# Expert stage of a fused tokenizer, attention and expert kernel: when the next expert's weights are reduced, scaled and split, and where GpSimd spreads their maximum

## The chip, the cores and the metric

The program runs on one core of a Trainium2 chip. The metric is the device time of one execution in microseconds (us). Three executions of the kernel before took 5543.83, 5550.59 and 5569.91 us; their median is 5550.59 us.

## What is computed

The reference tokenizes images, joins them with text tokens (14592 tokens of 192 features), applies a quantized attention and then a feed-forward layer with a shared part and 16 experts. Each expert takes the 1824 tokens with its highest scores. The change touches the experts alone:

```python
topk_score, topk_ids = jax.lax.top_k(scores.T, capacity)      # 16 experts x 1824 tokens
xg = x[topk_ids]
gate = jax.nn.silu(jnp.einsum('ecd,efd->ecf', xg, Wg))        # f = 768, d = 192
up = jnp.einsum('ecd,efd->ecf', xg, Wu)
out = jnp.einsum('ecf,edf->ecd', gate * up, Wd)
out = out * topk_score[..., None]
y = jnp.zeros((n, d), x.dtype).at[topk_ids.reshape(-1)].add(out.reshape(-1, d))
```

## The kernel before

Nine phases follow one another; the last, `expert_phase`, takes about the last 1300 us. It goes through the 16 experts in order, each in four chunks of 456 tokens (`NCHUNK` = 4, `WIDE` = 456, four groups of 114), 64 chunks in all. Chunk n belongs to expert n // 4, and its place in the expert, 0 to 3, is called q. Here e is an expert's number, so its chunks are 4e to 4e+3. The products are made in 16-bit floats in two parts (hi and lo) of every operand, so that weights have to be scaled by a power of two and split before use.

**TensorE** (`step`, from L2204) runs, for f = 0 to 5, `gate_up` of the new chunk (ten matmuls, L2183 to L2188), and behind f = 1 to 4 `down` of the old chunk, one group of 114 tokens each (18 matmuls, L2200 to L2202). Behind f = 3 it transposes the tokens of the chunk after the new one (`transpose_x`, L2167 and L2170), which needs them gathered. At f = 0 of an expert's first chunk `gate_up` waits for `w_split`, the expert's split weights. At each f it waits for `gated`, VectorE's gate of two positions before.

**ScalarE** makes the silu (L2240), one sixth of the coming expert's hi parts (`high_weights`, L2233), the hi part of x (L2224), and scales the output of `down` into `ex_o` (`scale_out`, L2249); for that it waits for `o_free`, the landed scatter of the chunk two before.

**VectorE** makes at each f the gate product and its two parts (`gate`, L2348, L2351, L2353), at f = 4 the lo part of x (L2334), and the work for the coming expert, spread over the chunks of the current one: three maxima (`max_weights`, L2287) at q = 0, f = 1, 3, 5; the power of two (`lift_weights`, L2296 to L2307) at q = 1, f = 5; six parts of the split (`low_weights`, L2326) at q = 2 and q = 3, f = 1, 3, 5. The sixth part increments `w_split`.

**SyncE** (L2085 to L2095) loads an expert's weights (2.1 MB in seven DMAs) into one of two sets of buffers when `w_split` says that the set has been split.

**GpSimd** has one queue, written out in `step(i, k)` (L2126 to L2143), one call for each chunk n: at q = 0 first `spread_max` (L2109: the maximum over the partitions, which `lift_weights` waits for), then four gathers of chunk n+3 (L2114), then a wait for `o_ready` and four scatters of chunk n into the output with addition (L2122), then a wait until these have landed:

```python
pool.wait_ge(o_ready, CH * n + CH + 2)
pool.sem_inc(pool_turn, 1)
scatter_add(k)

pool.wait_ge(added[k % 2], CH * 16 * (LOCAL // 2 * i + k // 2 + 1))
pool.sem_inc(o_free, 1)
```

Two scatters may not be in flight at once, since two chunks can add to the same token. Ahead of the gathers for an expert's first chunk `take_slots` (L2102) copies the list of tokens.

Of the kernel before, what the change touches and what calls it, by code (L numbers as in the profile page):

```python
# [1776 lines left out]
NCHUNK = HIS // CH  # L1777
# [218 lines left out]

X_LIFT, W_LIFT, H_LIFT = 2.0 ** 11, 2.0 ** 14, 2.0 ** -3
EXPONENT = 0x7F800000


def expert_phase(kit, x2_d, wg_t, wu_t, wd_t, out_d):
# [6 lines left out]
    with ExitStack() as ctx:  # L2008
# [43 lines left out]
        def after(i, k, d):  # L2052

            return (i + (k + d) // LOCAL, (k + d) % LOCAL)

        def exists(i, k):

            return not (type(i) is int and i >= EXPERTS // 2)
# [19 lines left out]
        def coming(i, k):  # L2078

            x = k // NCHUNK  # L2080
            return (i + x, 1 - x) if exists(i + x, 0) else None
# [15 lines left out]
        @block.gpsimd  # L2097
        def _(pool):
            def take_slots(i, x):

                one = kit.slots[:].rearrange("p (i x) h -> p x i h", x=2)[:, x, bass.ds(i, 1)].rearrange("p i h -> p (i h)")
                nc.gpsimd.tensor_copy(idx[x][:], one).then_inc(idx_ready, 1)  # L2102
                pool.wait_ge(idx_ready, 2 * i + x + 1)
                pool.sem_inc(pool_turn, 1)

            def spread_max(i, x):
                pool.wait_ge(max_ready, 2 * i + x + 1)
                pool.sem_inc(pool_turn, 1)
                nc.gpsimd.partition_all_reduce(wall[:], wmax[:], 128, RMAX).then_inc(max_all, 1)  # L2109

            def gather(k):
                x, q = divmod(k, NCHUNK)
                for j in range(CH):
                    nc.gpsimd.indirect_dma_start(  # L2114
                        out=xg[k % LANES][:, j], out_offset=None, in_=x2_d,
                        in_offset=bass.IndirectOffsetOnAxis(ap=idx[x][:, q * CH + j:q * CH + j + 1], axis=0))\
                        .then_inc(x_in[k % LANES], 16)

            def scatter_add(k):
                x, q = divmod(k, NCHUNK)  # L2120
                for j in range(CH):
                    nc.gpsimd.indirect_dma_start(  # L2122
                        out=out_d, out_offset=bass.IndirectOffsetOnAxis(ap=idx[x][:, q * CH + j:q * CH + j + 1], axis=0),
                        in_=o[k % 2][:, j], in_offset=None, compute_op=ALU.add).then_inc(added[k % 2], 16)

            def step(i, k):  # L2126
                n = LOCAL * i + k
                if k % NCHUNK == 0 and coming(i, k) is not None:
                    spread_max(*coming(i, k))
                ahead = after(i, k, 3)  # L2130
                if exists(*ahead):
                    if ahead[1] % NCHUNK == 0:
                        take_slots(ahead[0], ahead[1] // NCHUNK)
                    pool.wait_ge(t_ready, n + 1)
                    pool.wait_ge(sc_ready, n + 1)
                    pool.sem_inc(pool_turn, 1)
                    gather(ahead[1])
                pool.wait_ge(o_ready, CH * n + CH + 2)
                pool.sem_inc(pool_turn, 1)
                scatter_add(k)  # L2140

                pool.wait_ge(added[k % 2], CH * 16 * (LOCAL // 2 * i + k // 2 + 1))
                pool.sem_inc(o_free, 1)  # L2143

            spread_max(0, 0)
            take_slots(0, 0)
            for k in range(3):
                gather(k)
            with pool.Fori(0, EXPERTS // 2 - 1) as i:
                for k in range(LOCAL):  # L2150
                    step(i, k)
            for k in range(LOCAL):
                step(EXPERTS // 2 - 1, k)
# [64 lines left out]
        @block.scalar  # L2218
        def _(act):
            act.sem_inc(o_ready, 2)  # L2220

            def high_x(i, k):
                act.wait_ge(t_ready, LOCAL * i + k + 1 + 1)
                act.activation(xh[k % 2][:], t_ps[:, :, 0:WIDE], ACT.Copy, scale=X_LIFT).then_inc(x_hi, 1)  # L2224

            def high_weights(i, x, part):
                if part == 0:
                    act.wait_ge(lifted, 2 * i + x + 1)
                    act.wait_ge(down_ready, CH * NCHUNK * (2 * i + x - 1) + 1)
                t, raw, hi = ((0, wgr, wgh), (1, wur, wuh), (2, wdr, wdh))[part // 2]  # L2230
                size = FT // 2 if t == 2 else 1
                cut = slice(part % 2 * size, part % 2 * size + size)
                act.activation(hi[x][:, cut], raw[x][:, cut], ACT.Copy, scale=lift[x][:, t:t + 1]).then_inc(w_hi, 1)  # L2233

            def silu(i, k, f):
                n = LOCAL * i + k
                b, x = f % 2, k // NCHUNK
                act.wait_ge(gu_ready, FT * n + f + 1)
                act.wait_ge(gated, FT * n + f + 1)
                act.activation(g[b][:], g_ps[b][:, 0:WIDE], ACT.Silu, scale=unit[x][:, 0:1]).then_inc(silu_ready, 1)  # L2240

            def scale_out(i, k, j):
                n = LOCAL * i + k
                s = k % 2
                act.wait_ge(down_ready, CH * n + j + 1 + 1)
                if j == 0:
                    act.wait_ge(sc_ready, n + 1 + 1)
                    act.wait_ge(o_free, n + 1)
                act.activation(o[s][:, j], o_ps[:, j % 2, j // 2 * D:j // 2 * D + D], ACT.Copy,  # L2249
                               scale=sc[k % LANES][:, j:j + 1]).then_inc(o_ready, 1)  # L2250

            def step(new, old, far):
                for f in range(FT):
                    if f == 4 and far is not None:
                        high_x(*far)
                    if new is not None:
                        silu(*new, f)
                        if new[1] % NCHUNK >= 2 and f % 2 and coming(*new) is not None:
                            high_weights(*coming(*new), 3 * (new[1] % 2) + f // 2)
                    if 1 <= f <= CH and old is not None:  # L2260
                        scale_out(*old, f - 1)

            for part in range(6):
                t, raw, hi = ((0, wgr, wgh), (1, wur, wuh), (2, wdr, wdh))[part // 2]
                if part == 0:
                    act.wait_ge(lifted, 1)
                size = FT // 2 if t == 2 else 1
                cut = slice(part % 2 * size, part % 2 * size + size)
                act.activation(hi[0][:, cut], raw[0][:, cut], ACT.Copy, scale=lift[0][:, t:t + 1]).then_inc(w_hi, 1)
            high_x(0, 0)  # L2270
            step((0, 0), None, (0, 1))
            turn(act, step)

        @block.vector
        def _(v):
# [6 lines left out]
            def max_weights(i, x, t):  # L2282

                raw = (wgr, wur, wdr)[t]
                if t == 0:
                    v.wait_ge(w_in[x], 112 * i + 112)
                ins = v.tensor_reduce(wmax[:, t:t + 1], raw[x][:], AX.XY, ALU.max, apply_absolute_value=True)  # L2287
                if t == 2:
                    ins.then_inc(max_ready, 1)

            def lift_weights(i, x):
# [5 lines left out]
                v.drain()  # L2297
                v.tensor_scalar(power[x][:].bitcast(I32), wall[:].bitcast(I32), EXPONENT, None, ALU.bitwise_and)
                v.drain()
# [55 lines left out]
            def step(new, old, far):  # L2355
                for f in range(FT):
                    if f == 4 and far is not None:
                        low_x(*far)
                    if new is not None:
                        gate(*new, f)  # L2360
                        prep = coming(*new)
                        if f % 2 and prep is not None:
                            q = new[1] % NCHUNK
                            if q == 0:
                                max_weights(*prep, f // 2)
                            elif q == 1 and f == 5:
                                lift_weights(*prep)
                            elif q >= 2:
                                low_weights(*prep, 3 * (q % 2) + f // 2)

            for t in range(3):
                max_weights(0, 0, t)
# [1 line left out]
            for part in range(6):  # L2374
                low_weights(0, 0, part)
            low_x(0, 0)
            step((0, 0), None, (0, 1))
            turn(v, step)


# [78 lines left out]
```

## Time and profile before

| what | us |
|---|---|
| median of three executions (lowest, highest) | 5550.59 (5543.83, 5569.91) |
| the profiled execution, its own time | 5547.36 |
| its span, first to last instruction | 5545.5 |
| stretch 4242 to 5500 us of the span (most of the expert stage): TensorE busy | 1190.23 of 1258 |
| the same stretch: VectorE busy | 920.41 |
| the same stretch: GpSimd busy | 770.43 |
| the same stretch: ScalarE busy | 474.46 |

Busy time counts an engine's compute instructions and, on GpSimd, the time in which it writes the descriptors of its DMAs. A DMA's flight is not in it, nor is a wait for it. Matmuls are pipelined, so that TensorE's busy time is not that of TensorE at its peak.

### The profile page before, as it was taken

How to read it: one execution, taken by the hardware profiler on the slowest of the kernel's cores; microseconds unless marked ns; L12 is line 12 of the kernel's file. 1: busy time of each engine (PE TensorE's matmuls, PEld its weight loads, DVE VectorE, ACT ScalarE, POOL GpSimd, SP SyncE). 2: the span in 40 equal slices, each digit the busy share in tenths (PEclk: the TensorE clock that was granted, in tenths of full speed). 3: DMA queues.
4: the chain of work that ended last, by engine and by line, in shares of the span. 5: the costliest groups of instructions: out<-in, count | busy, mean ns of one | idle time of the engine just before them, and what ended most of it. 6: DMA issues, size and time to landing. Idle time of an engine off the chain costs nothing. (4 is left out here: it accounts for less than half of the span.)

```text
span 5545.5 us, 82112 instructions
## 1 busy us (share of the span) xinstructions
PE 3495.9 (63%) x26643; PEld 2079.4 (37%) x26643; DVE 3924.3 (71%) x5353; ACT 1855.1 (33%) x2254; POOL 1108.8 (20%) x764
## 2 busy tenths in 40 slices
PE   1554545311111577499983175179996999999998
PEld 0232323100000355244431032157774556555555
DVE  5556656699999799443436876667776777777775
ACT  0222212211110699366657422011112333333333
POOL 0000000111110444000000000000002666666665
PEclk9766767655555555555556555589997999999999
DMA  8877785644442232122235364112223443443332
GB/s 212 231 216 208 224 223 176 147 119 119 118 117 68 73 91 84 50 94 100 96 107 171 87 189 136 8 47 64 64 62 80 75 74 60 76 75 67 69 60 35
DMA packets 428530, 606.15 MB, mean 109 GB/s; under 512 B 130268, under 2 KB 354824, under 8 KB 415816
## 3 DMA queue, kind: packets, MB, share of 16 engines
q1 hardware_dynamic: 270280, 491.53, 32.1%
q0 software_dynamic: 106496, 54.78, 6.7%
q10 hardware_dynamic: 51584, 57.61, 3.5%
q8 instruction: 102, 1.67, 0.1%
q14 instruction: 68, 0.56, 0.0%
HBM read 405.69 MB, written 197.52 MB: 109 GB/s over the span
## 5 line engine op out<-in xcount | busy, mean ns | idle before, releaser
L610 PE MATMUL s_ps<-kb,qb 16*114 16x228 bf16 x1536 | 121.6, 413 | 655.2 <-DVE absmax L630 626.5
L2122 POOL DMA_INDIRECT out_dram<-ex_o,idx x256 | 491.8, 1921 | 121.6 <-issue 86.1
L349 PE MATMUL qv_ps<-xt,w_in_f 96*96 96x456 f32 x512 | 283.7, 717 | 263.6 <-ACT qk L434 234.7
L2348 DVE SCALAR_TENSOR_TENSOR ex_h<-ex_u_ps,we_unit,ex_g 128x456 f32<-128x456 f32 x384 | 264.7, 689 | 253.3 <-ACT ex_g L2240 246.4
L2240 ACT ACTIVATE ex_g<-ex_g_ps,we_unit 128x456 f32<-128x456 f32 x384 | 246.3, 641 | 575.9 <-PE ex_u_ps L2188 575.9
L1073 ACT ACTIVATE cx_a<-cx_s_ps,scalars 114x1368 int16<-114x1368 f32 x256 | 357.0, 1401 | 187.6 <-PE cx_s_ps L1028 186.5
L629 DVE TENSOR_REDUCE rowmax<-s_ps 114x1824 f32 x192 | 391.3, 2038 | 15.3 <-PE s_ps L610 15.3
L236 DVE TENSOR_REDUCE pooled<-patch_in 112x12 f32<-112x3072 f32 x112 | 371.1, 3343 | 38.9 <-DMA patch_in<-in_patches_dram 38.7
L630 DVE TENSOR_REDUCE absmax<-s_ps 114x1824 f32 x192 | 391.1, 2037 | 0.0
L2200 PE MATMUL ex_o_ps<-we_d_hi,ex_h_hi 128*114 128x192 f16 x1536 | 389.3, 253 | 2.7 <-DVE ex_h_lo L2353 2.7
L861 DVE TENSOR_REDUCE rowsum<-rs_e 114x1824 f32 x192 | 376.3, 2036 | 12.6 <-ACT rs_e L844 12.6
L2201 PE MATMUL ex_o_ps<-we_d_lo,ex_h_hi 128*114 128x192 f16 x1536 | 377.9, 246 | 0.0
L2202 PE MATMUL ex_o_ps<-we_d_hi,ex_h_lo 128*114 128x192 f16 x1536 | 377.9, 246 | 0.0
L2114 POOL DMA_INDIRECT ex_xg<-x_rows,idx x256 | 303.8, 1187 | 265.4 <-issue 223.2
L844 ACT ACTIVATE rs_e<-rs_s_ps,scalars 114x1824 f32<-114x1824 f32 x192 | 334.8, 1783 | 28.2 <-DVE rowsum L861 16.8
L610 PEld LDWEIGHTS s_ps<-kb,qb 16*114 16x114 bf16 x1536 | 52.4, 190 | 724.3 <-DVE absmax L630 695.3
L1092 DVE COPY cx_out<-cx_c_ps 128x228 f32<-128x228 f32 x192 | 75.9, 396 | 304.3 <-PE cx_c_ps L1043 304.3
L2353 DVE TENSOR_TENSOR ex_h_lo<-ex_h,ex_h_hi 128x456 f16<-128x456 f32 x384 | 246.8, 643 | 31.6 <-issue 3.6
L349 PEld LDWEIGHTS qv_ps<-xt,w_in_f 96*96 96x96 f32 x512 | 104.5, 214 | 425.3 <-ACT qk L434 247.6
L823 PE MATMUL rs_s_ps<-rs_kb,rs_q 32*114 32x228 bf16 x1536 | 162.8, 413 | 141.9 <-ACT rs_e L844 105.5
L569 ACT ACTIVATE q<-qf,scalars 128x1368 int16<-128x1368 f32 x32 | 45.9, 1434 | 588.8 <-POOL qb L587 535.9
L1957 DVE TENSOR_TENSOR hot_lo<-iota_lo,slot_lo 128x1824 bf16<-128x1824 bf16 x114 | 233.7, 2050 | 4.6 <-issue 4.2
(331 smaller groups left out, 8904.9 us busy)
## 6 DMA issues: line engine op xcount, KB each, us to landing
patch_in<-in_patches_dram SPq DMA_DIRECT2D x112, 1344.0 KB, 11.6
qk_columns<-qk ACTq DMA_DIRECT2D x32, 684.0 KB, 4.2
qf<-qk_columns SPq DMA_DIRECT2D x256, 85.5 KB, 3.6
kf<-qk_columns SPq DMA_DIRECT2D x256, 85.5 KB, 3.8
context_t<-cx_out SPq DMA_DIRECT2D x32, 684.0 KB, 3.4
mo_c<-context_t SPq DMA_DIRECT2D x32, 684.0 KB, 4.0
h_tokens<-h ACTq DMA_DIRECT2D x32, 342.0 KB
x_columns<-xt ACTq DMA_DIRECT2D x32, 342.0 KB, 4.1
```

The costliest lines, as they stand in the source:

```text
L236: v.tensor_reduce(pooled[odd][:, t], xin[:, t].rearrange("p (c x) -> p c x", c=CHAN), AX.X, ALU.add)\
L349: mm = pe.matmul(qv_ps[0:KP, m % 2, 0:PAIR], w_in[0:KP, c, m * KP:m * KP + KP], xt[s][:, c], start=(c == 0), stop=(c == KC - 1))
L629: v.tensor_reduce(out[0], src, AX.X, ALU.max)
L630: v.tensor_reduce(out[1], src, AX.X, ALU.max, apply_absolute_value=True).then_inc(s_used, 1)
L844: act.activation(e32[g % 3][:], s_ps[g % 2][:, :, 0:PAIR], ACT.Exp, scale=kit.scal[0:HALF, S4:S4 + 1]).then_inc(exped, 1)
L861: v.tensor_reduce(out[:, bass.ds(i, 1)], e32[g % 3][:].rearrange("p j (h k) -> p j h k", h=2), AX.X, ALU.add).then_inc(summed, 1)
L1073: act.activation(a16[g % 4][:], s_ps[g % 2][:, :, 0:PAIR], ACT.Exp, scale=kit.scal[0:HALF, S4:S4 + 1]).then_inc(exped, 1)
L2114: nc.gpsimd.indirect_dma_start(out=xg[k % LANES][:, j], out_offset=None, in_=x2_d, in_offset=bass.IndirectOffsetOnAxis(ap=idx[x][:, q * CH ...
L2122: nc.gpsimd.indirect_dma_start(out=out_d, out_offset=bass.IndirectOffsetOnAxis(ap=idx[x][:, q * CH + j:q * CH + j + 1], axis=0), in_=o[k % ...
L2200: pe.matmul(out, hh[s][:, f, cut], wdh[x][:, f], start=(f == 0), stop=False)
L2201: pe.matmul(out, hh[s][:, f, cut], wdl[x][:, f], start=False, stop=False)
L2202: mm = pe.matmul(out, hl[s][:, f, cut], wdh[x][:, f], start=False, stop=(f == FT - 1))
```

## The change

Three things move; no instruction is added or taken away, and all arithmetic is the same. The maxima go from f = 1, 3, 5 of q = 0 to f = 0, 1, 2. `lift_weights` goes from (q = 1, f = 5) to (1, 1). The six parts of the split (on ScalarE and VectorE) go from (2, 1), (2, 3), (2, 5), (3, 1), (3, 3), (3, 5) to (1, 3), (1, 5), (2, 1), (2, 3), (2, 5), (3, 1). On GpSimd `spread_max` goes from the start of the step with q = 0 to the step before it, between its gathers and its scatters.

```diff
+LIFT_AT = (1, 1)
+SPLIT_AT = ((1, 3), (1, 5), (2, 1), (2, 3), (2, 5), (3, 1))
...
             def step(i, k):
                 n = LOCAL * i + k
-                if k % NCHUNK == 0 and coming(i, k) is not None:
-                    spread_max(*coming(i, k))
                 ahead = after(i, k, 3)
                 if exists(*ahead):
...
                     gather(ahead[1])
+                new = after(i, k, 1)
+                if exists(*new) and new[1] % NCHUNK == 0 and coming(*new) is not None:
+                    spread_max(*coming(*new))
                 pool.wait_ge(o_ready, CH * n + CH + 2)
...
             for k in range(3):
                 gather(k)
+            spread_max(0, 1)
...
                         silu(*new, f)
-                        if new[1] % NCHUNK >= 2 and f % 2 and coming(*new) is not None:
-                            high_weights(*coming(*new), 3 * (new[1] % 2) + f // 2)
+                        if (new[1] % NCHUNK, f) in SPLIT_AT and coming(*new) is not None:
+                            high_weights(*coming(*new), SPLIT_AT.index((new[1] % NCHUNK, f)))
...
                         prep = coming(*new)
-                        if f % 2 and prep is not None:
+                        if prep is not None:
                             q = new[1] % NCHUNK
-                            if q == 0:
-                                max_weights(*prep, f // 2)
-                            elif q == 1 and f == 5:
+                            if q == 0 and f < 3:
+                                max_weights(*prep, f)
+                            elif (q, f) == LIFT_AT:
                                 lift_weights(*prep)
-                            elif q >= 2:
-                                low_weights(*prep, 3 * (q % 2) + f // 2)
+                            elif (q, f) in SPLIT_AT:
+                                low_weights(*prep, SPLIT_AT.index((q, f)))
```

The new file has two lines more at its top of the phase and one or two further down, so that L2326 of before is L2330 there, L2348 is L2352, L2114 is L2116, L2122 is L2124 and L2109 is L2111.

VectorE, q = 3 of an expert, f = 0 and 1, and then the end of that chunk, before (L2348, L2351, L2353 are one gate; L2326 is a part of the split):

```order
899 L2348 SCALAR_TENSOR_TENSOR ex_h<-ex_u_ps,we_unit,ex_g 128x456
900 L2351 CAST ex_h_hi<-ex_h 128x456
901 L2353 TENSOR_TENSOR ex_h_lo<-ex_h,ex_h_hi 128x456
902 L2313 REGISTER_ALU
903 L2326 SCALAR_TENSOR_TENSOR we_u_hi<-we_u_raw,we_lift,we_u_hi 64x768
...
924 L2348 SCALAR_TENSOR_TENSOR ex_h<-ex_u_ps,we_unit,ex_g 128x456
925 L2351 CAST ex_h_hi<-ex_h 128x456
926 L2353 TENSOR_TENSOR ex_h_lo<-ex_h,ex_h_hi 128x456
927 L2313 REGISTER_ALU
928 L2326 SCALAR_TENSOR_TENSOR we_d_lo<-we_d_raw,we_lift,we_d_hi 128x576
929 L2345 ISA
```

The same place with the change:

```order
902 L2349 REGISTER_ALU
903 L2352 SCALAR_TENSOR_TENSOR ex_h<-ex_u_ps,we_unit,ex_g 128x456
904 L2355 CAST ex_h_hi<-ex_h 128x456
905 L2357 TENSOR_TENSOR ex_h_lo<-ex_h,ex_h_hi 128x456
906 L2317 REGISTER_ALU
907 L2330 SCALAR_TENSOR_TENSOR we_d_lo<-we_d_raw,we_lift,we_d_hi 128x576
908 L2349 REGISTER_ALU
```

The fourth part stood behind the gate of f = 1 and the sixth behind that of f = 5; now the sixth stands behind the gate of f = 1, and nothing of the split is behind it.

GpSimd, the steps of q = 3 and of the next q = 0, before (L2107 and L2109 are `spread_max`, L2138 stands ahead of a wait for `o_ready`, L2142 ahead of one for landed scatters):

```order
116 L2114 DMA ex_xg<-x_rows,idx 114x272 x4
117 L2138 ISA
118 L2122 DMA out_dram<-ex_o,idx 14592x192 x4
119 L2107 ISA
120 L2109 ISA we_max_all<-we_max 128x3
121 L2134 REGISTER_ALU
122 L2114 DMA ex_xg<-x_rows,idx 114x272 x4
```

With the change:

```order
116 L2116 DMA ex_xg<-x_rows,idx 114x272 x4
117 L2109 ISA
118 L2111 ISA we_max_all<-we_max 128x3
119 L2141 ISA
120 L2124 DMA out_dram<-ex_o,idx 14592x192 x4
121 L2134 REGISTER_ALU
122 L2116 DMA ex_xg<-x_rows,idx 114x272 x4
```

The maximum was behind four scatters and the wait for their landing; now it is ahead of them, and behind the gathers.

## Rows read from the trace of the kernel before

**Rows 1.** Busy time by stretch (the columns stand in the first line):

```profile
core 0: us, PE busy (x) PEld busy (x) DVE busy (x) ACT busy (x) POOL busy (x), PEclk, DMA share, GB/s
4242.00:5500.00 1258.00, 1190.23 (x8740) 731.67 (x8739) 920.41 (x1575) 474.46 (x778) 770.43 (x521) 0.97 0.38 66
...
4558.00:4561.00 3.00, 2.85 (x8) 1.04 (x8) 0.02 (x1) 0.00 (x0) 2.39 (x3) 0.50 0.71 152
```

**Rows 2.** Waits, 4240 to 5500 us (who waited for whom: total, times, longest):

```profile
POOL out_dram L2122 <- issue: 73.8, 237, 0.8
...
PE ex_g_ps L2183 <- DVE we_d_lo L2326: 49.4, 14, 3.7
...
POOL out_dram L2122 <- ACT ex_o L2249: 21.2, 7, 8.8
```

**Rows 3.** Timeline of TensorE (start, duration, instruction, [idle before and releaser]): chunk 16 begins; transposes of 16:

```profile
4558.15 0.56 PE L2183 MATMUL ex_g_ps<-ex_x_hi,we_g_hi 128*128 128x456 f16 x1 [3.47 <-DVE we_d_lo L2326]
...
4548.43 0.56 PE L2167 MATMUL ex_t_ps<-ident,ex_xg 114*128 114x114 f32 x4
```

**Rows 4.** Timeline of ScalarE: the last output scaling of chunks 13, 14, 15, 16:

```profile
4534.35 0.42 ACT L2249 ACTIVATE ex_o<-ex_o_ps,ex_sc 114x192 f32<-114x192 f32 x1 [0.98 <-PE ex_o_ps L2202]
...
4552.88 0.42 ACT L2249 ACTIVATE ex_o<-ex_o_ps,ex_sc 114x192 f32<-114x192 f32 x1 [0.98 <-PE ex_o_ps L2202]
...
4576.44 0.42 ACT L2249 ACTIVATE ex_o<-ex_o_ps,ex_sc 114x192 f32<-114x192 f32 x1 [0.98 <-PE ex_o_ps L2202]
...
4596.88 0.42 ACT L2249 ACTIVATE ex_o<-ex_o_ps,ex_sc 114x192 f32<-114x192 f32 x1 [0.98 <-PE ex_o_ps L2202]
```

**Rows 5.** Timeline of GpSimd, steps 12 to 16 (first gathers, some scatters):

```profile
4512.45 1.22 POOL L2114 DMA_INDIRECT ex_xg<-x_rows,idx  x1 [0.50 <-PE ex_t_ps L2170]
...
4531.30 1.90 POOL L2114 DMA_INDIRECT ex_xg<-x_rows,idx  x1 [1.18 <-PE ex_t_ps L2170]
...
4536.40 1.13 POOL L2114 DMA_INDIRECT ex_xg<-x_rows,idx  x1 [0.30 <-issue]
4537.84 1.96 POOL L2122 DMA_INDIRECT out_dram<-ex_o,idx  x1 [0.30 <-issue]
...
4544.59 1.82 POOL L2122 DMA_INDIRECT out_dram<-ex_o,idx  x1 [0.31 <-issue]
4550.61 1.18 POOL L2114 DMA_INDIRECT ex_xg<-x_rows,idx  x1 [4.20 <-issue]
...
4556.44 1.89 POOL L2122 DMA_INDIRECT out_dram<-ex_o,idx  x1 [0.30 <-issue]
...
4562.92 1.82 POOL L2122 DMA_INDIRECT out_dram<-ex_o,idx  x1 [0.30 <-issue]
4572.75 1.45 POOL L2114 DMA_INDIRECT ex_xg<-x_rows,idx  x1 [8.02 <-issue]
...
4591.06 0.37 POOL L2109 PARTITION_ALL_REDUCE we_max_all<-we_max  x1 [3.82 <-DMA out_dram<-ex_o,idx]
4592.10 1.21 POOL L2114 DMA_INDIRECT ex_xg<-x_rows,idx  x1 [0.67 <-issue]
```

**Rows 6.** Timeline of VectorE: fourth and sixth part of the split, chunk 15:

```profile
4543.21 1.00 DVE L2326 SCALAR_TENSOR_TENSOR we_u_hi<-we_u_raw,we_lift,we_u_hi 64x768 f16<-64x768 f32 x1
...
4557.20 0.81 DVE L2326 SCALAR_TENSOR_TENSOR we_d_lo<-we_d_raw,we_lift,we_d_hi 128x576 f16<-128x576 f32 x1
```

**Rows 7.** Timeline of SyncE's queue: first and last DMA of one weight load:

```profile
4558.24 0.33 SPq L2092 DMA_DIRECT2D we_g_raw<-in_wg_t_dram  x1
...
4561.82 0.87 SPq L2095 DMA_DIRECT2D we_d_raw<-in_wd_t_dram  x1
```

**Rows 8.** DMA issues, 4250 to 5450 us (size of each, median us to landing):

```profile
we_d_raw<-in_wd_t_dram SPq DMA_DIRECT2D x13, 576.0 KB, 9.3
...
ex_xg<-x_rows,idx POOLq DMA_INDIRECT x236, 3.7
```

**Rows 9.** Timeline of GpSimd: first scatters of chunks 60, 61, 63, and the last scatter:

```profile
5482.29 1.87 POOL L2122 DMA_INDIRECT out_dram<-ex_o,idx  x1 [0.52 <-issue]
...
5500.77 1.83 POOL L2122 DMA_INDIRECT out_dram<-ex_o,idx  x1 [10.18 <-ACT ex_o L2249]
...
5530.99 1.83 POOL L2122 DMA_INDIRECT out_dram<-ex_o,idx  x1 [4.12 <-DMA out_dram<-ex_o,idx]
...
5537.38 1.82 POOL L2122 DMA_INDIRECT out_dram<-ex_o,idx  x1 [0.30 <-issue]
```

## Prediction

> **What bounds the kernel now.** Only the last phase changes, so I read only it: first the busy times by stretch, then the waits, then the timelines of TensorE, ScalarE and GpSimd over one expert. TensorE is busy for 1190 of 1258 us, GpSimd for 770 [rows 1]. That makes TensorE look like the bound, and the waits name its largest stall: 49.4 us, 14 times, on the last part of the weight split [rows 2]. At the start of chunk 16 TensorE stands for 3.47 us, and its first matmuls then run at a granted clock of 0.50, which is 1.2 GHz instead of 2.4 [rows 1, 3]. What this costs can be read from ScalarE, whose last output scaling ends each chunk: from 13 to 14 it is 18.53 us, from 14 to 15, across the stall, 23.56 [rows 4]. So the stall costs 5.03 us, 15 times: 75 us. (From 15 to 16 it is 20.44 us: a cost of the loop's turn every eight chunks, which stays.)
>
> GpSimd has to be read in another way. Its steps start at 4512.45, 4531.30, 4550.61, 4572.75, 4592.10: 18.9, 19.3, 22.1 and 19.4 us, 79.6 us for an expert [rows 5]. Each is gathers, scatters, and then a wait for the scatters to land (4.20, 8.02, 3.82 us), which no other engine can shorten. Did it ever wait for work? For ScalarE's output it waited 21.2 us in all, 7 times, 8.8 of it once, in the first chunk; everywhere else the scatters start 0.3 us after the gathers [rows 2]. **GpSimd is saturated too**: it works and waits for its own DMAs without a break, and its 79.6 us are nearly TensorE's own 4 x 18.53 + 5.03 = 79.2, to which the loop's turn adds about 1. The stall and GpSimd hide behind each other.
>
> The Trainium skill, "Perfetto Trace Analysis", section "Identifying the Most-Contended Engine", would have VectorE, ScalarE and GpSimd judged by occupancy; by that rule GpSimd, at 61%, has room, and the whole stall would be won. The rows of GpSimd's steps speak against it, and I give that outcome a small chance below.
>
> **The change part by part.** *The split, two slots earlier.* No instruction is added. The sixth part now ends behind the gate of q = 3, f = 1, where the fourth ended at 4544.2, not at 4558.0 [rows 6]. TensorE reaches the next expert 14 us later, so the 3.47 us wait and the slow clock after it go. Worth 75 us to TensorE. What is late next is GpSimd's queue.
>
> *Maxima at f = 0, 1, 2 and the power of two at q = 1, f = 1.* VectorE is busy 920 of 1258 us [rows 1]; at f = 0 and 1 it gets up to 3.5 us behind, but TensorE needs a gate only two positions later. Nothing, covered by the outputs of chunk q = 0's f = 1 to 4. If the cover fails, it is at most 2 us an expert of TensorE's time, which TensorE then has to spare.
>
> *The maximum over the partitions ahead of the scatters.* It takes 0.37 us and the next gather starts 1.0 us after it [rows 5]; it costs GpSimd the same before the scatters as behind them: nothing. It needs VectorE's third maximum, some 4 us ahead of the output that the scatters wait for anyway. Behind the waiting instruction stand the scatters, and `lift_weights` on VectorE now waits for it about 8 us after the last output of the chunk before. If GpSimd is later than that, VectorE stands, and at about 11 us TensorE.
>
> *What GpSimd gives back.* I call L the time from a chunk's last output to its first scatter; now it is 1 to 3.4 us (chunk 13: 4534.77 to 4537.84, 3.1 [rows 4, 5]). With TensorE 5 us faster per expert, L grows until something holds TensorE. The gathers do: the last of chunk 16 was issued at 4536.40, lands 3.7 us later, and the transposes ran at 4548.43 [rows 3, 5, 8], so 8.3 us of slack at L = 3.1, L at most 11.4. From then on GpSimd sets the pace, never waiting. The sum against the profiled execution's own time (5547.36 us, span 5545.5; the median of the runs is 3.2 us above it):
> (a) GpSimd's waits for output, without the first and without the usual 0.3 us each: 21.2 - 8.8 - 6 x 0.3 = 10.6 us [rows 2].
> (b) The end: the last three steps have no gathers, and GpSimd waits 10.18 us for chunk 61; from the first scatter of 60 to that of 63 are 48.7 us [rows 9]. With TensorE ahead by L = 9 to 11, its outputs for 61 to 63 come sooner, and the same way takes about 39 us: two chunks of 18.5 and a last one of 10.7 (it has no gate matmuls) less 9, and 0.9 of usual delay. 9.7 us.
> (c) The weight loads. SyncE's load starts when the split ends, at 4558.24, and its last DMA, issued at 4561.82, lands 9.3 us later, at 4571.1 [rows 7, 8]. It shares the DMA engines with the scatters of chunk 14 (DMA share 0.71 in that stretch [rows 1]), and these land 8.02 us after their last issue, not 4.20 [rows 5]: 3.8 us, once per load, 13 loads, 49 us in all. With the change the load starts at a chunk's f = 1 of q = 3, 9.6 us after the last output of q = 1, and ends 22.5 us after it. The scatters of q = 1 start at L and would land at L + 12.8. Now the load was in flight for 10.7 us of such a scatter's life and cost 3.8, so about 0.36 per us. At L = 2 to 7 it costs 2 to 4, as today; above 8 the scatter outlives the load, and the cost falls to nothing at L = 11.4. With L between 7 and 11 I take half, 1.9 us, from the third load on: 11 x 1.9 = 21 us won. The bounds are 0 and 49 us.
> Sum: 10.6 + 9.7 + 21 = 41 us. **5547.4 - 41.3 = 5506 us.** TensorE's other 34 us turn into waits for gathered tokens.
>
> **The rivals.** *The loads cost what they cost now* (c = 0): 5527 us. For it: each scatter still lies under a load for some L; against it: L must leave the region below 7 within three experts, at 4 to 5 us an expert.
> *The loads cost nothing any more* (c = 49): 5478 us. It needs L near 11 at every load, but the loop's turn takes 2 us of L every eight chunks, and a load over the gathers holds TensorE by the landing of tokens.
> *GpSimd does not bind*, as by the page's rule: all 75 us, 5472 us. It needs GpSimd's steps to shorten below 75 us an expert; even without any load cost they sum to 79.6 - 3.8 = 75.8.
> *Slower: the load starves the scatters.* The load now begins within GpSimd's own wait for landing (at L = 1: last issue at 9.6, load from 9.6 to 22.5). Were scatter packets held back to the load's end, that wait would be 13 us instead of 8.02: 13 x 5 = 65 us, less 20, so 5592 us. It decides against the kernel when the wait grows by more than 20/13 = 1.6 us. Against it: the loads now let scatters through (3.8 us for 10.7 of overlap), and a longer wait makes L grow, out of the region.
> *The change does nothing*, since the stall was on something else: 5547 us. The waits and the timeline name the split at 14 of the 15 starts of an expert [rows 2, 3].
>
> **How the numbers follow.** About 0.5%, 28 us, is what a measurement of this kernel can tell from no change; from the median of 5550.6 that is 5523. Forecast (5490 to 5520): 0.57. Loads as now (5520 to 5538): 0.22. Loads free (5476 to 5490): 0.12. GpSimd not binding (below 5476): 0.03. Slower or nothing: 0.06, of which half over 5578. The range leaves out what is under 5472 and above 5536, less than 0.2. Faster by over 0.5%: 0.57 + 0.12 + 0.03 + a tenth of the second case, 0.74; slower 0.03; the same 0.23.
>
> **What would show it.** Right: TensorE no longer waits for the split, and its clock no longer falls at every expert; a new wait for gathered tokens (L2167 on the DMA) of some 30 us or more; GpSimd's waits for output gone but for the first; L at 7 to 11 us; the landing wait of 8 us now behind scatters of q = 1, and shorter. Wrong: L staying under 5 us, or landing waits of 8 us and more at every load (then 5527 or slower), or GpSimd still waiting for output with TensorE never standing (then TensorE got slower at some other place, VectorE at f = 0 to 2 first).

## The result, and the profile after

The changed kernel took 5513.67 us (median of six executions, 5506.01 to 5522.49), the kernel before, run beside it, 5547.62 us (median of six). The ratio is 0.9927, 95% interval 0.9904 to 0.995: faster by 0.7%, which is 40 us (28 to 53). The forecast was 5506 us, in a range of 5472 to 5536.

The two profiled executions took 5547.36 and 5513.38 us, 34 us apart, but that is not what the expert stage gained. Its first gate product starts at 4256.5 us instead of 4245.1, because the phases ahead of it, whose code is the same, were 11.4 us slower in this execution (10 us of it by the end of the tokenizer). From that first gate product to the last instruction the stage took 1300.4 us before and 1254.9 us after: **45.5 us less**, where the prediction had 41.3. All runs below are compared by this **stage time** as well as by their medians, since it leaves out what the earlier phases add or take by chance (in the thirteen profiles the first gate product starts anywhere from 4242.6 to 4265.4 us). But each stage time is that of one profiled execution, and it has noise of its own: the seven chunks behind a turn of the loop took 138 to 144 us in sum in all profiles but e1's, for no reason that the runs show, so a difference of some 7 us or less between two stage times ranks nothing by itself.

Busy time by stretch of the changed kernel, first the stage, then a stretch in which TensorE stalls (columns: us, PE, PEld, DVE, ACT, POOL busy with instruction counts, granted clock, DMA share, GB/s):

```profile
4254.00:5474.00 1220.00, 1181.63 (x8790) 735.27 (x8788) 917.67 (x1584) 476.13 (x782) 771.21 (x522) 0.99 0.39 68
4550.00:4553.00 3.00, 0.95 (x5) 0.96 (x6) 0.00 (x0) 0.00 (x0) 2.69 (x2) 0.61 1.05 215
```

GpSimd is busy for 771.21 us, as it was [rows 1], and TensorE's mean clock has gone from 0.97 to 0.99 of full speed. The waits of the changed kernel, 4240 to 5490 us (who waited for whom: total, times, longest):

```profile
PE ex_t_ps L2171 <- DMA ex_xg<-x_rows,idx: 63.9, 10, 40.2
...
POOL out_dram L2124 <- ACT ex_o L2253: 14.8, 1, 14.8
DVE we_max_all L2300 <- POOL we_max_all L2111: 13.1, 8, 3.2
```

The 49.4 us for the split [rows 2] are gone: no row names `we_d_lo` any more. In its place TensorE waits for gathered tokens; 40.2 us of these 63.9 are the phase's beginning, and the rest, 24 us in nine waits, is new. GpSimd waits for output once, at the beginning, and not again before the end of the phase: its queue sets the pace. (TensorE's waits for VectorE's gate, 9.3 us in eight before, are 6.4 us in six.) The timeline of ScalarE shows the same start of an expert as the rows before did: the last output scalings of chunks 22, 23 and 24:

```profile
4709.58 0.42 ACT L2253 ACTIVATE ex_o<-ex_o_ps,ex_sc 114x192 f32<-114x192 f32 x1 [0.98 <-PE ex_o_ps L2206]
...
4728.10 0.42 ACT L2253 ACTIVATE ex_o<-ex_o_ps,ex_sc 114x192 f32<-114x192 f32 x1 [0.98 <-PE ex_o_ps L2206]
...
4748.45 0.42 ACT L2253 ACTIVATE ex_o<-ex_o_ps,ex_sc 114x192 f32<-114x192 f32 x1 [0.98 <-PE ex_o_ps L2206]
```

From 22 to 23, where 23.56 us stood [rows 4], it is now 18.52 us; from 23 to 24 it is 20.35 us, the turn of the loop, as before. The timeline of GpSimd, steps 21 to 24 (first gathers, the maximum over the partitions, first scatter of chunk 23):

```profile
4694.99 1.58 POOL L2116 DMA_INDIRECT ex_xg<-x_rows,idx  x1 [1.17 <-issue]
...
4715.12 1.26 POOL L2116 DMA_INDIRECT ex_xg<-x_rows,idx  x1 [5.42 <-issue]
...
4733.65 1.18 POOL L2116 DMA_INDIRECT ex_xg<-x_rows,idx  x1 [4.27 <-issue]
...
4739.40 0.33 POOL L2111 PARTITION_ALL_REDUCE we_max_all<-we_max  x1
4739.92 1.91 POOL L2124 DMA_INDIRECT out_dram<-ex_o,idx  x1 [0.18 <-issue]
...
4752.95 1.19 POOL L2116 DMA_INDIRECT ex_xg<-x_rows,idx  x1 [4.56 <-issue]
```

The output of chunk 23 is ready at 4728.52 and its scatters start at 4739.92: L (the time from a chunk's last output to its first scatter) is 11.4 us, where it was 1 to 3.6. The load of weights began at 4700.3 us, and it cost the landing 5.42 - 4.3 = 1.1 us, where it had cost 3.8 [rows 5]. Where a load came over late gathers, TensorE stood instead; the transposes of chunk 16:

```profile
4552.05 1.02 PE L2171 MATMUL ex_t_ps<-ident,ex_xg 114*128 114x114 f32 x4 [4.84 <-DMA ex_xg<-x_rows,idx]
```

GpSimd did not wait there: L fell from 12.2 us to 4.6, and grew again. The end, first scatters of chunks 60, 61, 62 and 63:

```profile
5457.46 1.88 POOL L2124 DMA_INDIRECT out_dram<-ex_o,idx  x1 [0.30 <-issue]
...
5469.98 1.84 POOL L2124 DMA_INDIRECT out_dram<-ex_o,idx  x1 [4.12 <-DMA out_dram<-ex_o,idx]
...
5484.53 1.84 POOL L2124 DMA_INDIRECT out_dram<-ex_o,idx  x1 [6.28 <-issue]
...
5496.94 1.84 POOL L2124 DMA_INDIRECT out_dram<-ex_o,idx  x1 [4.15 <-DMA out_dram<-ex_o,idx]
```

From the first to the last of these are 39.5 us, where 48.7 us stood [rows 9]. The 6.28 us ahead of chunk 62 are some 2 us more than a landing: there GpSimd, which has no gathers left to write, waits for output again.

### The profile page after: what moved, and what is told of

Read it like the earlier page. It is cut to its first block and busy times, and to the rows that moved or that the text cites. A ratio compares the mean times of both kernels' runs of the same rounds, so it can differ in the third digit from the quotient of the medians.

```text
span 5511.5 us, 82119 instructions
## 1 busy us (share of the span) xinstructions
PE 3477.3 (63%) x26643; PEld 2074.8 (38%) x26643; DVE 3916.1 (71%) x5353; ACT 1854.2 (34%) x2254; POOL 1106.5 (20%) x764
## 5 line engine op out<-in xcount | busy, mean ns | idle before, releaser
L2124 POOL DMA_INDIRECT out_dram<-ex_o,idx x256 | 485.8, 1898 | 105.0 <-issue 81.9
L2352 DVE SCALAR_TENSOR_TENSOR ex_h<-ex_u_ps,we_unit,ex_g 128x456 f32<-128x456 f32 x384 | 264.7, 689 | 182.4 <-ACT ex_g L2244 167.8
L2116 POOL DMA_INDIRECT ex_xg<-x_rows,idx x256 | 308.0, 1203 | 298.3 <-issue 288.2
L243 DVE BATCH_NORM_STATS2 stats<-h 114x6 f32<-114x192 f32 x128 | 36.4, 347 | 286.0 <-ACT h L409 285.7
```

Source lines behind the costliest of these rows:

```text
L2116: nc.gpsimd.indirect_dma_start(out=xg[k % LANES][:, j], out_offset=None, in_=x2_d, in_offset=bass.IndirectOffsetOnAxis(ap=idx[x][:, q * CH ...
L2124: nc.gpsimd.indirect_dma_start(out=out_d, out_offset=bass.IndirectOffsetOnAxis(ap=idx[x][:, q * CH + j:q * CH + j + 1], axis=0), in_=o[k % ...
```

## The experiments

The theory is that two engines were equally slow before, TensorE with its stall and GpSimd with its queue, and that with the stall gone GpSimd's queue is the bound, made longer by every weight load that lies over its scatters. The rivals give the pace to TensorE or VectorE, or the gain to another part of the change. The table has all runs, each with its stage time. The third column is the sum of GpSimd's waits for landing behind the scatters of q = 1 and q = 2, over the 13 experts during which a load runs, less 4.3 us for each (the wait without a load); the fourth is the time against the kernel before, with its 95% interval.

```
kernel                              stage us   load cost us   ratio to before
before                               1300.4       45.8        1
changed                              1254.9       24.8        0.9927 (0.9904 to 0.995)
e1  maximum behind the landing       1290.9       30.5        0.9981 (0.9965 to 0.9997)
e2  maximum ahead, split as before   1297.0       45.7        1.0    (0.9984 to 1.0016)
e3  load after the landing           1230.5        2.3        0.9883 (0.9858 to 0.9908)
e4  changed, thin loads              1225.3       -2.1        0.9881 (0.9857 to 0.9905)
e5  before, thin loads               1297.4        0.2        0.9998 (0.9976 to 1.0021)
e6  changed, three scatters          1211.4        0.3        0.9851 (0.9818 to 0.9884)
e7  before, three scatters           1294.1       49.1        1.0004 (0.9988 to 1.002)
e8  load signalled behind scatters   1253.1       26.1        0.9923 (0.9899 to 0.9947)
e9  e3, list copied in the landing   1222.7        1.1        0.986  (0.9839 to 0.9881)
e10 e9, maximum in the landing too   1218.4        2.3        0.9851 (0.9825 to 0.9878)
e11 load in the middle of scatters   1271.9       47.0        0.9935 (0.9909 to 0.996)
```

### e1: the maximum over the partitions back behind the landing

```diff
...
                 n = LOCAL * i + k
+                if k % NCHUNK == 0 and coming(i, k) is not None:
+                    spread_max(*coming(i, k))
                 ahead = after(i, k, 3)
...
-                new = after(i, k, 1)
-                if exists(*new) and new[1] % NCHUNK == 0 and coming(*new) is not None:
-                    spread_max(*coming(*new))
...
-            spread_max(0, 1)
...
```

> The changed kernel with one part undone: the maximum over the partitions is again behind the scatters of q = 3 and their landing, while the power of two stays at q = 1, f = 1. Theory (GpSimd's queue sets the pace, and TensorE can be at most some 11 us ahead of it): the maximum now comes L + 13.5 us after the last output of q = 3, VectorE stands in lift_weights until then, and TensorE is held as soon as that is over 11 us. So TensorE stalls at every expert by 3 us or more even at L = 1, L cannot grow, GpSimd waits for output again, and the time goes back to 5535 to 5555 us. Rival (the place of the maximum is a detail, the split's slots did it all): 5514 us, as the changed kernel.

Measured: 5548.76 us, ratio 0.9981, stage 1290.9 us: 36 of the 45.5 us are given back. Waits, 4240 to 5460 us:

```profile
DVE we_max_all L2298 <- POOL we_max_all L2111: 101.3, 14, 9.2
PEld ex_g_ps L2185 <- DVE ex_h L2350: 66.9, 32, 5.3
...
PE ex_g_ps L2185 <- DVE ex_h L2350: 60.2, 26, 5.0
...
POOL out_dram L2124 <- ACT ex_o L2251: 49.0, 15, 15.3
```

VectorE stands in `lift_weights` for the maximum, 7.2 us at each of 14 experts, TensorE stands for the gate behind it, and GpSimd waits for output again, once per expert. L falls back to 1.0 us at the start of every expert. So the place of the maximum is no detail: without it the early split is worth 9.5 us of stage time in place of 45.5.

### e2: the maximum ahead of the scatters, alone

```diff
-LIFT_AT = (1, 1)
-SPLIT_AT = ((1, 3), (1, 5), (2, 1), (2, 3), (2, 5), (3, 1))
+LIFT_AT = (1, 5)
+SPLIT_AT = ((2, 1), (2, 3), (2, 5), (3, 1), (3, 3), (3, 5))
```

> The other part alone: the maxima at f = 0, 1, 2 and the maximum over the partitions ahead of the scatters, as changed, but power of two and split in the slots of before. Theory: TensorE still waits for the split at each expert (3.5 us and the slow clock), and GpSimd's queue is as long as before, so 5540 to 5552 us, no difference from before. Rival (getting the maximum out from behind the landing shortens GpSimd's step by about 1 us per expert): 5530 us.

Measured: 5557.73 us against 5558.15 for the kernel before on this chip, ratio 1.0 (0.9984 to 1.0016). TensorE's wait for the split is there again, 4240 to 5460 us:

```profile
PE ex_g_ps L2187 <- DVE we_d_lo L2330: 49.7, 14, 3.6
```

The two parts alone give 9.5 us (e1) and nothing that can be told from noise (e2, 3.4 us of stage time); together they give 45 us.

### e5 and e7: what the kernel before could have gained from GpSimd

In e5 the loads of experts 2 to 15 are cut to two rows of each piece; the same edit in the changed kernel is e4:

```diff
...
-            with sp.Fori(0, EXPERTS // 2) as i:
+            def load(i, x, rows):
...
+            load(0, 0, 128)
+            load(0, 1, 128)
+            with sp.Fori(1, EXPERTS // 2) as i:
                 for x in range(2):
...
+                    load(i, x, 2)
...
```

> The kernel before with the loads of experts 2 to 15 cut to two rows of each piece, as in the changed kernel's run with thin loads; what it computes from there on uses the weights of experts 0 and 1. The waits for landing under a load (3.8 us, 13 times, 49 us) go from GpSimd's queue. Theory: before the change TensorE, with the stall on the split, was as slow as GpSimd, so TensorE alone now sets the pace and next to nothing is won: 0 to 8 us against before, with GpSimd waiting for output some 50 us. Rival (GpSimd alone bound the kernel before): 40 to 49 us won.

In e7 one of four scatters per chunk is left out, in the kernel before (and in e6 in the changed one):

```diff
...
-                for j in range(CH):
+                for j in range(CH - 1):
                     nc.gpsimd.indirect_dma_start(
...
-                pool.wait_ge(added[k % 2], CH * 16 * (LOCAL // 2 * i + k // 2 + 1))
+                pool.wait_ge(added[k % 2], (CH - 1) * 16 * (LOCAL // 2 * i + k // 2 + 1))
...
```

> The kernel before with three of four scatters per chunk; the fourth group is not added to the output. Theory: TensorE with its stall on the split keeps 79 to 80 us an expert, GpSimd waits for it: 0 to 10 us won against before. Rival (GpSimd's queue alone bound the kernel before): it would win what the thin loads and the shorter steps give, 60 us or more.

Measured: e5 0.9998 (0.9976 to 1.0021), e7 1.0004 (0.9988 to 1.002). e5 took 46 us of load cost out of GpSimd's queue, e7 144 us of writing scatters (9.6 us per expert), and the kernel before gained nothing from either that can be told from noise (3.0 and 6.3 us of stage time). GpSimd spent it waiting for output: its idle time between the gathers and the scatters of chunks 1 to 60, 30 us before, was 75 us in e5 and 160 us in e7 (18 us of each are the usual 0.3 us per chunk). The waits of e5, then of e7 (both 4240 to 5440 us):

```profile
POOL out_dram L2128 <- ACT ex_o L2255: 66.4, 19, 8.8
...
PE ex_g_ps L2189 <- DVE we_d_lo L2332: 50.1, 14, 3.8
```

```profile
POOL out_dram L2122 <- ACT ex_o L2249: 78.9, 32, 8.9
...
PE ex_g_ps L2183 <- DVE we_d_lo L2326: 48.6, 14, 3.5
```

So before the change TensorE's stall was a bound by itself, and GpSimd, almost without slack beside it, was the next one.

### e4 and e6: the same edits in the changed kernel

> The changed kernel with the loads of experts 2 to 15 cut to two rows of each piece (seven DMAs as before, almost no bytes); what it computes from there on uses the weights of experts 0 and 1. It measures what the loads cost. Theory: GpSimd's landing waits are all 4.3 us, 26 us less, 5482 to 5492 us. Rival (TensorE's pace): only TensorE's waits for late gathers under a load go, and if those set the pace the time falls by their sum, some 60 us, to 5455 us; if gates set it, 5514 us.

> The changed kernel with three of four scatters per chunk; the fourth group of 114 tokens is not added to the output. GpSimd's step is 2.1 us shorter, 8.6 us an expert, 67 to 69 us. Theory: GpSimd no longer binds, TensorE shows what it can do without the stall, 75.1 us an expert: 5465 to 5480 us, L back at 1 to 3 us, no waits for gathered tokens. Rival (TensorE's or VectorE's own pace holds the changed kernel at its time): 5514 us.

Measured: e4 5489.8 us, stage 1225.3, 29.6 us under the changed kernel; e6 5475.12 us, stage 1211.4, 43.5 us under it. The same two edits that gave nothing before now give 30 and 43 us: the bound has moved to GpSimd. e6 also shows how far TensorE can go. Its waits, 4240 to 5440 us:

```profile
POOL out_dram L2124 <- ACT ex_o L2253: 92.4, 33, 14.8
...
PE ex_t_ps L2171 <- DMA ex_xg<-x_rows,idx: 39.6, 1, 39.6
```

The only wait for gathered tokens left is that of the beginning, L is 1.0 to 1.6 us throughout, and the stage is 1300.4 - 1211.4 = 89 us shorter than before. The 75 us that the prediction gave to TensorE are therefore there. By ScalarE's last output scaling of each chunk, 78 of the 89 us lie in the chunks that held the stall (5.2 us each on average, where the prediction had 5.03), 6 in the turns of the loop, one of which took 23.3 us before, and 4 behind the last output, where e6 has only three scatters to write.

### e3: each load after a landing

```diff
...
                     sp.wait_ge(w_split, 2 * i + x - 1 + 2)
+                    sp.wait_ge(load_turn, 2 * i + x + 1)
...
                 pool.sem_inc(o_free, 1)
-
+                if k % NCHUNK == 1:
+                    pool.sem_inc(load_turn, 1)
+
+            pool.sem_inc(load_turn, 3)
...
```

The last line stands ahead of all steps and lets the first three loads pass.

> The changed kernel, with one wait more on SyncE: a weight load starts only when the scatters of q = 1 have landed, so that it runs under the next gathers, which GpSimd does not wait for. Nothing else differs. In the changed kernel's profile the waits for landing under a load sum to 26 us more than the ordinary 4.3 us each. Theory: these go, TensorE waits more for gathered tokens, 5485 to 5495 us. Rival (the pace is TensorE's, held by late gathers and by its gates): loads over the gathers make these later, 5514 us or more.

Measured: 5483.38 us, ratio 0.9883 (0.9858 to 0.9908), stage 1230.5, 24.4 us less than the changed kernel, for 22.5 us less load cost; the time of 5483.38 us is just under the 5485 to 5495 us of the theory. SyncE's first DMA of a load and GpSimd's first gathers of steps 26 and 27:

```profile
4771.84 0.33 SPq L2096 DMA_DIRECT2D we_g_raw<-in_wg_t_dram  x1
```

```profile
4772.73 1.18 POOL L2118 DMA_INDIRECT ex_xg<-x_rows,idx  x1 [4.43 <-issue]
4791.12 1.18 POOL L2118 DMA_INDIRECT ex_xg<-x_rows,idx  x1 [4.24 <-issue]
```

The load starts 0.9 us ahead of the gathers, behind the landing. At the 12.9 us that one load took in rows 7 and 8 it is over, by that estimate, before the next scatters have been written, and both waits for landing are the ordinary ones. TensorE's waits for tokens are 11.7 us in eight (without the beginning), less than the 24 us of the changed kernel.

### e8 and e11: loads where they should hurt most

In e8 the increment stands behind the scatters, ahead of the wait for their landing; the rest is as in e3:

```diff
...
                 scatter_add(k)
+                if k % NCHUNK == 1:
+                    pool.sem_inc(load_turn, 1)
...
```

> The changed kernel with the weight load put where it should hurt most: it waits for GpSimd's last scatter of q = 1 to be issued, so the whole load lies over the landing. It prices the rival that would have made the change slower. Theory (scatter packets get through beside a load, slowed by about 0.36 us per us): landing waits of 6 to 8 us instead of 4.3, 13 times, so 5508 to 5535 us. Rival (a load holds scatters back to its end): waits of 14 us and more, 5600 us.

Measured: 5513.62 us, load cost 26.1 us, as the changed kernel. The run was not what it was meant to be. SyncE's first DMA of a load, then GpSimd's last gather and first scatter of step 13:

```profile
4540.59 0.33 SPq L2096 DMA_DIRECT2D we_g_raw<-in_wg_t_dram  x1
```

```profile
4540.82 1.13 POOL L2118 DMA_INDIRECT ex_xg<-x_rows,idx  x1 [0.31 <-issue]
4542.25 1.88 POOL L2126 DMA_INDIRECT out_dram<-ex_o,idx  x1 [0.30 <-issue]
...
4555.61 1.18 POOL L2118 DMA_INDIRECT ex_xg<-x_rows,idx  x1 [5.02 <-issue]
```

The signal stands behind four scatters in GpSimd's queue, yet the load had begun before the first of them was written. It is the load that this very increment releases, the seventh, which needs a count of 7: three from the start and one from each of steps 1, 5, 9 and 13. Six of the 13 loads began ahead of the first scatter, by 1.1 to 2.1 us, and all of them at least 1.5 us before the last was written. So e8 does not put the load where it was meant to. But from its 13 loads, those of e1 and those of the changed kernel one can read what a load costs by where it starts. Started 0.2 to 1.5 us before GpSimd ends writing the last scatter (e1, e8 and the changed kernel) it adds 1.4 to 3.9 us to the landing; 3.6 to 7.4 us before, 2.9 to 5.2; 7.9 to 8.0 us before, 1.9 to 3.1; 9.4 us before, 0.4 to 1.4; 10 us before, 0.3 to 1.5; 11 us before, 0 to 0.4. All loads of e1 are of the first kind. It is the place of the rival that would have made the change slower, and they cost 2.3 us each on average, not the 9 us of scatters held back to the load's end.

e11 gives the first of the scatters a semaphore of its own, and the load waits for its landing:

```diff
...
+                        .then_inc(first if j == 0 and k % NCHUNK == 1 else added[k % 2], 16)
...
+                if k % NCHUNK == 1:
+                    pool.wait_ge(first, 32 * i + 16 * (k // NCHUNK + 1))
+                    pool.sem_inc(load_turn, 1)
...
```

> The changed kernel with every weight load started when the first of four scatters of q = 1 has landed (a run with the load signalled by GpSimd behind its scatters had started it earlier than meant, as the engine passes the signal on while it still writes descriptors; this one waits for a landing, so it can't). The load then lies over the last scatters and the landing, at every L. Theory: it costs 4 to 4.5 us per load, as at the same places of the changed kernel, 13 x 4.2 = 55 us where the changed kernel has 25: about 5540 us, near the kernel before, and L reaches its bound all the same. Rival (a load holds scatters back to its end, 12 us): 13 x 8 = 104 us, 5590 us.

Measured: 5522.2 us, ratio 0.9935 (0.9909 to 0.996), stage 1271.9, 17.0 us over the changed kernel for 22.2 us more load cost. SyncE's first DMA, then GpSimd's last scatter of step 29 and the next gather:

```profile
4871.74 0.33 SPq L2097 DMA_DIRECT2D we_g_raw<-in_wg_t_dram  x1
```

```profile
4873.06 1.83 POOL L2127 DMA_INDIRECT out_dram<-ex_o,idx  x1 [0.30 <-issue]
4883.05 1.28 POOL L2119 DMA_INDIRECT ex_xg<-x_rows,idx  x1 [8.16 <-issue]
```

All loads but the first start 3 us before the end of the last scatter's writing, and they cost 3.6 us each. The estimate of 4.2 us each, and with it the 5540 us, was too high, and the rival of held-back scatters (8 us each) is out: even with every load at that place the kernel is faster than before.

### e9 and e10: a shorter queue

e9 is e3 with `take_slots` ahead of the wait for the landing instead of behind it; e10 puts `spread_max` there too, the power of two at (1, 3) and the split in the six slots after it.

```diff
...
-                    if ahead[1] % NCHUNK == 0:
-                        take_slots(ahead[0], ahead[1] // NCHUNK)
...
                 scatter_add(k)
+                later = after(i, k, 4)
+                if exists(*later) and later[1] % NCHUNK == 0:
+                    take_slots(later[0], later[1] // NCHUNK)
...
```

> The kernel with the load after the landing, and one step more: GpSimd copies the next expert's list of tokens while it waits for the scatters of q = 0 to land, instead of behind that wait. This takes about 1.3 us per expert out of GpSimd's queue, 75.7 to 74.4 us, below TensorE's 75.1. Theory: 12 to 20 us less than the kernel with the load after the landing, 5463 to 5472 us, and GpSimd begins to wait for output. Rival (what is left belongs to another engine): no gain, 5483 us.

> As the kernel with the list of tokens copied during the landing, and the maximum over the partitions also put there (behind the scatters of q = 3, ahead of the wait for their landing), the power of two at q = 1, f = 3 and the split in the six slots after it. Another 0.6 us per expert less in GpSimd's queue. Theory: TensorE is the bound by then, so nothing within 4 us of the kernel without it; if GpSimd still binds, 9 us less.

Measured: e9 5479.94 us, stage 1222.7, 7.8 us less than e3 and not 12 to 20: the wait behind the scatters of q = 0 fell only from 4.82 to 4.22 us on average, 0.6 us per expert. GpSimd did not begin to wait for output either: L grew to 8 us, and TensorE still waited 5.7 us for tokens. e10 5472.65 us, stage 1218.4, 4.3 us less again, near what its theory allowed. TensorE's longest waits in e10, 4270 to 5500 us:

```profile
PE ex_g_ps L2193 <- DVE ex_h L2358: 6.2, 3, 2.2
PE ex_g_ps L2193 <- issue: 3.7, 3, 1.3
```

None is for tokens, every chunk but those behind a turn of the loop and the last takes TensorE 18.5 us as in e6, and L stays at 1 to 3.7 us: TensorE sets the pace. GpSimd has next to no slack beside it, though: over chunks 1 to 60 it waited for output for less than 2 us in all. So the two are balanced again, with no stall. The 7 us above e6 lie in the turns of the loop (3.4 us) and behind chunk 62. By its median e10 is the fastest that computes all of the output, 0.9851 of the kernel before, but e3, e9 and e10 lie too near each other for the medians to rank them, and by stage time e3 is the slowest of the three, while e9 and e10 differ by less than the noise.

## Why the prediction was right, and where its sizes were off

**What bounds the kernel now: right, and shown.** GpSimd saturated beside TensorE's stall, the two balanced, was the step on which all rested. e5 and e7 against e4 and e6 are its test: the same relief of GpSimd is worth nothing before and 30 and 43 us after. The occupancy rule of the Trainium skill ("Perfetto Trace Analysis", "Identifying the Most-Contended Engine") would have given all 75 us at 5472; GpSimd's occupancy is 63% in the changed kernel too (771 of 1220 us), and it is the bound. The measurement decides against the rule here: of an average step of GpSimd's, 19.5 us, it is busy for 12.3, and some 4.5 of the rest are its wait for its own scatters.

**Term (a), GpSimd's waits for output, 10.6 us, and term (c), the loads, 21 us: the sum near, the detail luck.** Together 31.6; measured from the first scatter of chunk 0 to that of chunk 60: 1204.8 us before, 1168.7 after, 36.1 us. Of it the load cost fell by 45.8 - 24.8 = 21.0 us, term (c) to the tenth, though by luck in the detail: the loads cost 8.2 us of landing wait at step 1, 4.3 at step 13 and 8.8 at step 41, as L ran up to its bound and fell back several times, not a steady half. (Before the change a load cost 3.5 us on average, not the 3.8 of the one that the prediction read.) The remaining 15.1 us are (a), which measures 12, and things not foreseen: the scatters of q = 1 took 8.59 us in place of 9.28 on average, 10 us in 15 experts, while those of the other places took 4 us more and the gathers another 4. Why GpSimd wrote them faster or slower no run shows.

**Term (b), the end, 9.7 us:** 48.7 - 39.5 = 9.2.

**The bound of L, 11.4 us from the gathers' slack:** measured 12.2, in four steps of the changed kernel. That TensorE then stands for tokens was right. The forecast of 30 us or more of such waits was too high, 24 us in nine. Their price was near the 34 us of the prediction all the same, since a stall costs more than its wait: the chunks of q = 2, in which these waits lie, took TensorE 328.7 us in sum, and 295.6 in e6, 33 us less. The granted clock was 0.61 in the stretch of the stall shown above.

**The maximum at no cost:** right, and the new wait of VectorE, named as starting at about 8 us of L, is there: 13.1 us in eight waits, none of which stops GpSimd. It costs GpSimd 0.24 us per expert at its new place and gives 0.25 back at the old one. What the prediction did not say is how much the edit is worth: its sum has no term for it, and e1 shows that without it the rest is worth 9.5 us of stage time in place of 45.5.

**The total:** 41.3 us foreseen, 45.5 in the stage, 34 between the medians and 40 by the ratio. The 5506 us were missed by 8 us, which is less than what the unchanged phases vary by (the 11.4 us above). That the sum came within 5 us of the stage is in part luck, as the parts of (a) and (c) show.

## What to carry to other kernels

An engine that waits for its own DMAs is busy, whatever its busy time says: add up the queue, instruction by instruction and landing by landing, and ask how often it ever waited for anyone else. Where two engines are equally slow, relieving one shows nothing until the other is relieved as well, so an experiment that takes work off one of them in both kernels, before and after, tells which is the bound. And a large transfer that nobody waits for still has a price at the queue beside it: put its start where that queue waits for nothing (here, in e3, it was worth another 24 us).

## What the runs showed of the hardware that had not been expected

A semaphore increment on GpSimd's queue, written behind indirect DMAs, took effect before these were written: in e8 the load that it released began at 4540.59 us, 1.7 us before the first of the four scatters ahead of it. Such an increment does not tell that a DMA has gone out. In e11 a wait for the first scatter's own completion stands ahead of the increment, and there the load began behind the first scatters, as meant.

A load of 2.1 MB beside scatters does not hold them back to its end. Started 3 us before the end of the last scatter's writing it adds 3.6 us to a wait of 4.3, and started 11 us before at most 0.4, although it lies over the writing of all four. It looks as if what counts is whether the load is still in flight when they would land: at the 12.9 us of the load in rows 7 and 8, one started 11 us before the end is over 2 us behind it. That is worked out from these times, and no run tests it by itself.
